# The softmax denominators of a cross-attention: the two key halves summed inside the TensorE accumulation in place of an addition on GpSimd

## The diff under test

The addition of the two key halves on GpSimd (`add_halves`, 16 calls) goes, with its buffer `pts` and its semaphore. The matrix of ones is multiplied with each half of the exponentials themselves, and the two products are accumulated in PSUM: 8 products for each call of `values` in place of 4. The first two quarters of the shared weights that are split (c of 3 and 2) now have a wait of their own, for 8 completed calls of `values`; the others wait for 12 as before.

```diff
             def split_weights(n, c):
 
-                if c < 2:
-                    pool.wait_ge(pv_done, 12)
-                    apart(pool)
+                pool.wait_ge(pv_done, 8 if c >= 2 else 12)
+                apart(pool)
...
-            def add_halves(b, q):
-
-                pool.wait_ge(pt_ready, 8 * b + 4 * q + 4)
-                if b > 0:
-                    pool.wait_ge(pv_done, 2 * b + q - 1)
-                apart(pool)
-                nc.gpsimd.tensor_tensor(pts[:, q, :, :], pt[:, q, 0, :, :], pt[:, q, 1, :, :], ALU.add).then_inc(pts_ready, 1)
...
             for b in range(B):
-                if b > 0:
-                    add_halves(b - 1, 1)
                 if b < B - 2:
                     rests_q(b + 2)
                 if b < B - 3:
                     normalise(b + 3)
-                add_halves(b, 0)
                 if b < B - 3:
                     add_bias(b + 3)
                 if b == 0:
                     rests_k(7)
                 if b >= 4:
                     split_weights(b - 4, B - 1 - b)
-            add_halves(B - 1, 1)
...
-                pe.wait_ge(pts_ready, 2 * b + q + 1)
-                for j in range(4):
-                    r = 32 * j
-                    ins = pe.matmul(ps[r:r + 32, PV, S:2 * S], ones32[:, :], pts[:, q, j, :], start=True, stop=True,
-                                    tile_position=(0, r))
+                for k in range(QT):
+                    for j in range(4):
+                        r = 32 * j
+                        ins = pe.matmul(ps[r:r + 32, PV, S:2 * S], ones32[:, :], pt[:, q, k, j, :],
+                                        start=(k == 0), stop=(k == QT - 1), tile_position=(0, r))
                 ins.then_inc(pv_done, 1)
```

More of the change, by code:

```diff
@@ L798, in middle @@
         ut = sb("ut1", [P, 2, S])
-        pts = g.wring[:, 3, 0:2 * 4 * S].rearrange("p (q j c) -> p q j c", q=2, j=4)
         def v_at(b):
@@ L822, in middle @@
         o_done, x_done, rec_ready, own_added = sem("b_o_done"), sem("b_x_done"), sem("b_rec"), sem("b_own_added")
-        own_done, own_read, pts_ready = sem("b_own_done"), sem("b_own_read"), sem("b_pts")
+        own_done, own_read = sem("b_own_done"), sem("b_own_read")
         ps = g.ps
```

## The program it belongs to

```python
def _L1_xattn_ref(src, tgt, src_mask, tgt_mask, W_src, b_src, W_tgt, b_tgt, W_out, b_out):
    # b = 8 batches, 256 queries, 256 keys, 8 heads of 32; src 512 wide, tgt 256 wide
    src_trans = (jnp.einsum('bsf,of->bso', src, W_src) + b_src) * src_mask[:, :, None]
    tgt_trans = (jnp.einsum('btf,of->bto', tgt, W_tgt) + b_tgt) * tgt_mask[:, :, None]
    ...
    scores = jnp.einsum('bthd,bshd->bhts', q, k) / np.sqrt(HEAD_DIM)
    scores = jnp.where(src_mask[:, None, None, :] == 0, -jnp.inf, scores)
    attn = jax.nn.softmax(scores, axis=-1)
    tgt_update = jnp.einsum('bhts,bshd->bthd', attn, v).reshape(b, t, OUT_SIZE)
    cat_tgt = jnp.concatenate([tgt, tgt_update], axis=2)
    return jnp.einsum('btf,of->bto', cat_tgt, W_out) + b_out
```

## Where the time went without the edit

| | before |
|---|---|
| median of 3 runs | 1270.02 us (1267.48 to 1275.51) |
| the profiled execution | 1268.68 us, span 1266.9 us |
| busy in the span, TensorE (matmuls) | 1123.3 us, 89% |
| VectorE, ScalarE, GpSimd | 706.6, 534.3, 577.1 us |
| 367 to 386 us: TensorE, VectorE, ScalarE, GpSimd busy | 15.64, 13.80, 7.20, 9.76 of 19 us |
| granted clock of TensorE, 348 to 367, 367 to 386, 386 to 405 us | 0.82, 0.91, 1.00 |
| granted clock, 405 to 424, 424 to 446 us | 0.86, 0.74 |

### Its profile

The page is one execution under the profiler, slowest core; times in us unless marked ns, Lnnn a source line. Parts: engine busy times, 40 slices in busy tenths (PEclk is TensorE's granted clock), DMA queues, the critical chain, the costliest instruction groups (busy, mean ns, idle before and its releaser), DMA issues.

```text
span 1266.9 us, 26547 instructions
## 1 busy us (share of the span) xinstructions
PE 1123.3 (89%) x9289; PEld 986.9 (78%) x9290; DVE 706.6 (56%) x1595; ACT 534.3 (42%) x881; POOL 577.1 (46%) x691
## 2 busy tenths in 40 slices
PE   1898979978878759998699999999999999999993
PEld 0455557767666449997699999999999999999992
DVE  4677744366677568986354444455444544444541
ACT  1566642222433336765243433444434434334430
POOL 5344202553547523332314655655555556546544
PEclk9999989988989879998799999999999999999997
DMA  7422325763434060111477888988888888888812
GB/s 196 151 46 44 123 68 157 208 186 102 126 98 130 26 236 31 39 37 44 169 296 270 286 275 265 309 285 264 283 285 293 279 277 290 273 268 305 288 22 27
DMA packets 100121, 233.08 MB, mean 184 GB/s; under 512 B 17017, under 2 KB 70121, under 8 KB 99402
## 3 DMA queue, kind: packets, MB, share of 16 engines
q1 hardware_dynamic: 75162, 198.95, 44.6%
q0 software_dynamic: 21584, 29.91, 11.3%
q10 hardware_dynamic: 3296, 3.21, 0.8%
HBM read 203.90 MB, written 29.23 MB: 184 GB/s over the span
## 4 chain that ended last, share of the span: by engine, by line
PE 47%; DMA 2%; issue 1%; POOL 0%; DVE 0%; ACT 0%; POOLq 0%
PE ps L2521 32%; PE ps L129 10%; PE ps L2541 3%; DMA out<-zq,to_b 2%; PE ps L2507 1%; PE ps L2505 0%; POOL out L2338 0%; DVE w_lo L2400 0%; POOL out L2341 0%; DVE gt_lo L2394 0%; DVE za L2409 0%; ACT sil L2461 0%; DVE zq L2419 0%; ACT xt L2452 0%; ACT xt L2454 0%
## 5 line engine op out<-in xcount | busy, mean ns | idle before, releaser
L2521 PE MATMUL ps<-xt,wring 128*128 128x160 f32 x3072 | 441.9, 301 | 0.7 <-ACT xt L2454 0.7
L2521 PEld LDWEIGHTS ps<-xt,wring 128*128 128x128 f32 x3072 | 423.4, 191 | 7.7 <-issue 6.6
L2388 DVE TENSOR_TENSOR gt<-ps,sil 128x384 f32<-128x384 f32 x128 | 70.8, 553 | 324.8 <-ACT sil L2461 324.8
L2338 POOL DMA_INDIRECT out<-za,to_a x64 | 102.2, 1597 | 200.8 <-DVE zq L2419 94.3
L2461 ACT ACTIVATE sil<-ps 128x480 f32<-128x480 f32 x128 | 73.2, 572 | 260.4 <-PE ps L2521 260.4
L129 PE MATMUL ps<-w_hi,gt_hi 128*128 128x256 f32 x384 | 115.3, 300 | 0.0
L129 PE MATMUL ps<-w_lo,gt_hi 128*128 128x256 f32 x384 | 108.4, 282 | 0.0
L129 PE MATMUL ps<-w_hi,gt_lo 128*128 128x256 f32 x384 | 108.4, 282 | 0.0
L2476 ACT ACTIVATE gt_hi<-gt 128x384 fp32r<-128x384 f32 x128 | 67.0, 523 | 95.5 <-DVE gr L2389 95.5
L439 DVE TENSOR_REDUCE qpad<-ps 128x2 f32<-128x512 f32 x128 | 83.7, 687 | 33.1 <-PE ps L618 32.5
L2341 POOL DMA_INDIRECT out<-zq,to_b x64 | 85.8, 1341 | 19.5 <-issue 19.5
(11 more groups left out here) (296 smaller groups left out, 2352.7 us busy)
## 6 DMA issues: line engine op xcount, KB each, us to landing
wring<-in_experts SPq DMA_DIRECT2D x148, 768.0 KB, 5.6
w2x<-in_experts SPq DMA_DIRECT2D x32, 768.0 KB, 7.4
wring<-in_experts SPq DMA_DIRECT2D x16, 576.0 KB, 7.1
ks<-k_dram SPq DMA_DIRECT2D x48, 128.0 KB
qs<-q_dram SPq DMA_DIRECT2D x48, 128.0 KB
k_dram<-kparts SPq DMA_DIRECT2D x8, 512.0 KB, 3.5
q_dram<-qparts SPq DMA_DIRECT2D x8, 512.0 KB, 2.9
ctx_t<-in_ctx_t ACTq DMA_DIRECT2D x6, 512.0 KB, 5.0
```

What stands on the lines that cost most here:

```text
L2338: pool.indirect_dma_start(a["out"], bass.IndirectOffsetOnAxis(ap=to_a[:, s % 2:s % 2 + 1], axis=0), za[:, s, :], None, compute_op=ALU.add) ...
L2388: dve.tensor_tensor(gt[:, s % 2, f, :], up[:, :, 0:P], sil[:, h, :, 0:P], ALU.mult)
L2521: ins = pe.matmul(ps[:, UP + 2 * h + n, f * CAP:(f + 1) * CAP], w1[s % RING][:, d, c:c + P], xt[:, s, d, :], start=(d == 0), stop=(d == 1))
```

## Timing with the edit

Change in run time: -0.96%.

| | before | after |
|---|---|---|
| median, same comparison | 1272.32 us (1267.48 to 1275.51) | 1258.2 us (1257.23 to 1260.75) |
| ratio | | 0.9904 (95% interval 0.988 to 0.9927) |
| profiled execution, span | 1268.68, 1266.9 us | 1260.75, 1258.8 us |
| from GpSimd's first subtraction for q to the next stage's first memset | 304.05 to 454.41: 150.36 us | 307.01 to 444.97: 137.96 us |
| TensorE busy, granted clock in that stretch | 117.49 us, 0.89 | 114.84 us, 0.96 |

By the ratio the kernel became 12.2 us faster; the two medians lie 14.1 us apart. In the two profiles the changed stage is 12.4 us shorter (150.36 - 137.96). Their spans differ by 8.1 us only, because the profiled execution of after came to the stage 3.0 us later and took 1.3 us more behind it, in work that the change doesn't touch.

What follows compares the result with a forecast made beforehand. TensorE, the busiest engine, was taken to stand still mostly at the output projection, 20.4 us waiting for `ut`. Cost 6.7 us against gains of 6.5 (multiplications) and 2.8 (clock) gave 1267 us, range 1259 to 1275.

Steps and rivals of the forecast that it cites:

- The direction and the mechanism: Second attention: without GpSimd's sums VectorE multiplies faster, TensorE stops shorter before the output projection; 1267 us, slightly faster.
- the term for the clock: Output projection: shorter stops give back some of the matmuls' slowness behind them, 0.35 us in each of 8 batches, 2.8 us.
- The rival: Weight splits and bias addition keep multiplications slow, clock stays down, doubled product costs 10.4 us: about 1277 us; no own chance.
- Slow multiplications: VectorE's 16 multiplications ahead of TensorE's wait: 9.2 us to be had, 6.5 counted because weight splits hit two or three.
- The doubled ones product: TensorE's added ones matmuls: 5.2 us at most for the second head group, 1.5 for the other calls, 6.7 us cost.
- the longer product of the first head group: Eight ones-product calls run while the row of maxima comes by DMA, so only 1.5 us was counted for them.

## Afterwards

### Why the prediction had the right cause and too small a size

The forecast was 1267 us, 3 us under before, from 1259 to 1275; measured were 1258.2 us, 12.2 us less by the ratio of 0.9904 (0.988 to 0.9927). That is just outside the low end. The direction and the mechanism held, and the change stayed within 1%, though barely; the term for the clock was far too small. The rival, in which the multiplications and the clock stay as they were, was added up wrong: 1270 us and a doubled product that costs all its 10.4 us make 1280 us and not 1277.

**The main cause.** While GpSimd added the exponentials' halves, VectorE's multiplication of numerators by reciprocals took up to 2.40 us in place of 0.42. It is the last thing that TensorE's output projection waits for, so TensorE stood still for 2.77 us ahead of the projection that starts at 370.65 us (1.5 to 3.0 us in the other batches), and in that projection its granted clock was 0.54 and not 1.00. The projection took 3.1 to 3.8 us in six of eight batches in place of 1.99. With all sums kept on GpSimd and TensorE's work as after, the kernel took 1271.72 us (ratio 1.002, 0.999 to 1.005): no gain. With the eight overlapping sums alone gone it took 1256.29 us (0.9879, 0.9831 to 0.9927), with the other eight alone gone 1268.4 us (0.9997, 0.9973 to 1.0021). So it is the overlap, and not the number of instructions on GpSimd or TensorE's freedom of them. Nor is it the new wait of the weight splits: from the first projection to the third, ahead of every split, the kernel took 38.0 us before and 32.0 after, 31.1 with the overlapping sums alone gone, 36.9 with the other eight alone gone and 38.3 with all sums kept.

**Slow multiplications: right.** The forecast counted 6.5 us less in VectorE's multiplications, with two or three of them still hit by the weight splits. They went from 16.1 to 9.5 us, three were hit (0.98, 1.91 and 1.10 us), and TensorE's wait went from 20.4 to 13.3 us. The Trainium skill, page "SBUF — State Buffer", section on the two separate sides of SBUF, says that a VectorE instruction with two inputs in SBUF and a GpSimd instruction that reads SBUF exclude each other, the first to start blocking the other for its whole length. For GpSimd's sums the traces agree: the multiplication ended 0.27 us behind the sum before, and 0.28 us behind it with the sums kept. They don't for its scaling of rows, as told in the last part.

**The doubled ones product: right in busy time, unproved in cost.** The forecast charged 6.7 us. The busy time rose by 6.4 us, from 10.4 to 16.8. But a kernel with no sums and half of that product, its denominators leaving out half of the keys, took 1257.07 us (0.9893, 0.9853 to 0.9933), which is not apart from after. With two matmuls put into each of its stops as well it came to 1253.15 us (0.9862, 0.9827 to 0.9897), and those matmuls may have gained by themselves. So no run shows a cost of the product, and a few microseconds are not ruled out, where the forecast took its whole busy time off the gain.

**The clock: the step that failed.** The forecast named the slow projection behind the stop and gave it 0.35 us in a batch, 2.8 us in all, as if a shorter stop gave back only a fraction of it. The projection alone went from 25.0 to 18.0 us, 7.0 us, and the rest of TensorE's work gained as well: the granted clock over the stage rose from 0.89 to 0.96. Its busy time in the stage fell by 2.65 us although the ones product had added 6.4, so everything else together took 9.1 us less. The clock is shown to count by the kernel before with nothing taken away and four useless matmuls put into each stop: multiplications as slow as ever (15.9 us), projection 15.9 us in place of 25.0, and 1259.65 us in all (0.992, 0.9887 to 0.9952). The table of before had shown the size of it: eight projections at 1.99 us are 15.9 us, and they took 25.0, so 9.1 us were to be had, and two of the eight did run at 1.99. A shorter stop did not bring this in every execution: with the overlapping sums alone gone, the profiled one (1261.95 us, the longest of four) spent 22.6 us in the projection. The page "TensorE: Matmul & The Clock Gate" of the Trainium skill, section "HAM oscillation", tells of a kernel that waits for DMA between its groups of matmuls and starts each group at the low clock. Six of the eight batches of before agree (3.1 to 3.8 us in place of 1.99), though TensorE waits for VectorE here; two ran at the high clock.

**The sum.** In the stage of the two profiles TensorE's busy time fell by 2.65 us and its idle time by 9.8 us (150.36 - 117.49 = 32.9 against 137.96 - 114.84 = 23.1), 12.4 us together. Of the 9.8 us of idle time 7.1 are the wait for `ut` (20.4 to 13.3) and 1.3 the wait for the row of maxima (2.6 to 1.3 us), behind which some of the longer product of the first head group hides, as was forecast.

### What to carry to other kernels

Before an off-path instruction of GpSimd is called free, look in the timeline for what VectorE does beneath it: compare the shortest and the longest time of the same VectorE instruction, and see whether TensorE waits behind it. Price a stop of TensorE at its length plus what the matmuls behind it lose against their fastest time in the same stage. Here the stops before were 20.4 us and the projections behind them lost another 9.1. Where the stop can't be shortened, a few matmuls put into it can be worth more than they cost.

### What the runs showed of the hardware

The same multiplication was not slowed by every GpSimd instruction that reads SBUF. Here it runs inside GpSimd's subtraction and scaling of rows (two instructions, 2.43 us together), in the kernel before with matmuls put into its stops, at its full speed:

```profile
362.26 2.43 POOL L1003 TENSOR_SCALAR y<-x_state,mv,rstd 128x256 f32<-128x256 f32 x2
...
362.89 0.42 DVE L1191 TENSOR_TENSOR ut<-wring 128x256 f32<-128x256 f32 x1
```

In the Trainium skill's words (the page "SBUF — State Buffer", practical consequences) it would have been held up here as well; the measurement decides, for this pair of instructions, that it wasn't. Twice, where it started 0.1 us behind such a scaling, it took 0.72 and 0.73 us. What held it up to the end in these traces were GpSimd's additions and subtractions of two tensors, and also its casts, which read a single one. Here is a cast in the kernel with the overlapping sums alone gone; the multiplication ends 0.28 us behind it:

```profile
411.18 1.15 POOL L962 CAST sw_hi<-wring 128x1152 fp32r<-128x1152 f32 x1 [1.17 <-PE ps L1656]
...
411.53 1.08 DVE L1189 TENSOR_TENSOR ut<-wring 128x256 f32<-128x256 f32 x1
```

So the number of tensors that GpSimd reads doesn't decide it, and what does stays open.

TensorE's clock did not fall behind every long stop. In the batch that starts its projection at 389.40 us the kernel before stood still for 2.69 us and then ran at 1.00, 1.99 us for the projection, where stops of 2.77 us in the two batches ahead of it cost 3.78 and 3.68. And it fell behind short ones too: with the overlapping sums alone gone, a stop of 1.32 us was followed by a projection of 3.68 us at a granted clock of 0.54, where the same stop in the kernel after was followed by one of 1.99 us at 1.00. So the length of a stop alone doesn't settle its price, which differs between batches of one run, and the executions of one kernel spread (1267.48 to 1275.51 us before).
